# The order of the start: first pair's rows, gather, fills and constants in a language-model tower

**Trace summary.** How to read it: one execution, slowest core, us unless ns; L and a number is a source line. 1 busy time by engine, 2 the same in 40 slices (tenths; PEclk the granted TensorE clock), 3 DMA queues, 4 the chain that set the end, 5 groups by cost and what they waited for, 6 DMA issues and landing times.

```text
span 1477.8 us, 25659 instructions
## 1 busy us (share of the span) xinstructions
PE 1320.9 (89%) x8082; PEld 599.4 (41%) x8144; DVE 1106.1 (75%) x2348; ACT 762.3 (52%) x1191; POOL 655.3 (44%) x1245
## 2 busy tenths in 40 slices
PE   0556879999999999999999999999999999999988
PEld 0324344434344444444353444444443534333322
DVE  2446677887888788888878888888888787747444
ACT  0332637374655646473746556464737465453432
POOL 5467547636363644536363636445363433321000
PEclk9657979999999999999999999999999999999989
DMA  5003021202030201202030202011020202020000
GB/s 126 8 8 55 4 47 27 38 9 57 10 55 1 59 5 34 28 19 44 8 55 8 55 1 58 5 34 28 19 44 8 50 9 49 10 49 9 1 8 8
DMA packets 39908, 42.58 MB, mean 29 GB/s; under 512 B 23040, under 2 KB 33664, under 8 KB 38272
## 3 DMA queue, kind: packets, MB, share of 16 engines
q1 hardware_dynamic: 35760, 37.71, 11.1%
q0 software_dynamic: 4096, 4.20, 3.6%
HBM read 27.87 MB, written 14.02 MB: 28 GB/s over the span
## 4 chain that ended last, share of the span: by engine, by line
PE 58%; DVE 20%; issue 8%; ACT 5%; POOL 2%; DVEq 1%; ACTq 0%; POOLq 0%
PE psum L552 55%; DVE hh L1289 4%; DVE nm L1164 3%; PE psum L558 2%; ACT pr L915 2%; DVE xg L1282 1%; PE psum L644 1%; POOL x L1327 1%; DVE st L1006 1%; DVE st L1004 1%; DVE dlt L1088 1%; DVE uT L1057 1%; DVE t L1159 1%; DVE mt L1105 1%; DVE mt L1129 1%
## 5 line engine op out<-in xcount | busy, mean ns | idle before, releaser
L1289 DVE TENSOR_TENSOR hh<-psum,sl 128x1024 f32<-128x1024 f32 x192 | 234.3, 1221 | 119.1 <-ACT sl L951 56.2
L951 ACT ACTIVATE sl<-psum 128x1024 f32<-128x1024 f32 x192 | 196.4, 1023 | 219.9 <-PE psum L552 206.0
L1164 DVE TENSOR_REDUCE nm<-psum 128x1 f32<-128x384 f32 (+3 forms) x352 | 210.5, 636 | 31.9 <-PE psum L552 31.1
L552 PE MATMUL psum<-xh,w 64*128 64x512 f32 x768 | 218.5, 642 | 9.2 <-DVE x L1190 5.7
L552 PE MATMUL psum<-xg,w 64*64 64x512 f32 (+1 forms) x1024 | 207.3, 617 | 4.9 <-DVE hh L1289 3.3
L915 ACT ACTIVATE pr<-psum 128x512 f32<-128x512 f32 (+1 forms) x352 | 171.8, 565 | 43.7 <-PE psum L552 42.4
L552 PE MATMUL psum<-hh,w 128*64 128x512 f32 x768 | 189.7, 601 | 0.0
L552 PE MATMUL psum<-maskb,identb 128*128 128x128 bf16 (+2 forms) x704 | 172.5, 245 | 9.2 <-issue 4.6
L1327 POOL DMA_INDIRECT x<-in_table,idxc x128 | 123.4, 964 | 41.9 <-issue 39.1
L552 PE MATMUL psum<-ks,qs 128*128 128x128 bf16 (+3 forms) x482 | 110.5, 301 | 9.8 <-DVE nm L1164 7.5
L552 PE MATMUL psum<-qs,ks 128*128 128x512 bf16 (+2 forms) x352 | 105.1, 346 | 14.5 <-ACT pr L915 8.1
(11 more groups left out here) (224 smaller groups left out, 2299.5 us busy)
## 6 DMA issues: line engine op xcount, KB each, us to landing
qs<-qscr SPq DMA_DIRECT2D x32, 256.0 KB
qscr<-qp SPq DMA_DIRECT2D x16, 384.0 KB, 2.5
qs<-qscr SPq DMA_DIRECT2D x32, 128.0 KB
out<-ot SPq DMA_DIRECT2D x32, 128.0 KB, 2.0
kscr<-kp SPq DMA_DIRECT2D x16, 192.0 KB, 2.7
ks<-kscr SPq DMA_DIRECT2D x16, 192.0 KB
x<-in_table,idxc POOLq DMA_INDIRECT x128, 3.4
ks<-kscr SPq DMA_DIRECT2D x16, 128.0 KB
```

The lines of the kernel that those rows point to most:

```text
L552: return pe.matmul(out, lhsT, rhs, start=start, stop=stop, **k)
L951: act.activation(sl[:, u % 2, :, :], h1pair, ACT.Silu).then_inc(s["silu"], 1)
L1164: dve.tensor_reduce(out=nm[:, t, b * NH + h:b * NH + h + m], in_=sring[u % 2][:, 0:m * w].rearrange("p (h w) -> p h w", w=w), axis=AX, op= ...
L1289: tt(out=hh[:, k % 3, :, :], in0=h3pair, in1=sl[:, k % 2, :, :], op=ALU.mult).then_inc(s["hh"], 1)
```

**Starting point.**

| | us |
|---|---|
| time, median of 3 | 1479.11 |
| the profiled execution's own time | 1479.69 |
| its span | 1477.8 |
| PE busy | 1320.9 (89%) |
| DVE busy | 1106.1 (75%) |
| POOL busy | 655.3 (44%) |
| last constant (`sele`) landed, first cast of it starts at | 23.05 |
| ScalarE's first table load, at 29.11, takes | 1.28 |
| first matmul starts at | 37.04 |
| indirect gather, median from issue to landing | 3.4 |

**Reference program.**

```python
h = layer_slice[input_ids]                 # gather of 64-wide rows, layer 3 of a 32000 x 512 table
h = h + attn(layernorm(h))                 # q, k, v, gates = x @ W + b; scan over 512 steps
h = h + ffn(layernorm(h))                  # rmsnorm, causal attention with rope, top 2 of 8 experts

def _layernorm(x, axis=-1, eps=1e-05):
    m = jnp.mean(x, axis=axis, keepdims=True)
    v = jnp.var(x, axis=axis, keepdims=True)
    return (x - m) / jnp.sqrt(v + eps)
```

**Modification.** The indices of the first pair (8 of 128 columns) are turned into rows first, the other 120 columns behind them. POOL fills only `half3`, then waits for the first pair's rows, issues its eight gathers, and makes the other eight fills behind these, ahead of its next step `g2.0`. The three expert weights (`w1`, `w3`, `w2`) leave the 24 constants; SyncE issues them when the first gather has landed, and TensorE waits for them at its first expert step, `h0.0`. ScalarE runs a one-column `Square` at the very start and waits for the constants at `g4.0` instead of ahead of everything; VectorE does so at `g6.0`, where it also makes the casts that stood ahead of the fill. `self32`, the place into which `sele` is loaded, moves from `ab[:, 0]`, which `g1` writes, to `ab[:, 1]`.

```diff
-LOADS = 24
+LOADS = 21
+LATE_LOADS = 3
-ROW_STEPS = 6
+ROW_STEPS = 6 * 2
-        self32 = ab[:, 0, 0:NE * D]
+        self32 = ab[:, 1, 0:NE * D]
...
             sp.dma_start(self32, a["sele"]).then_inc(loaded, 16)
+            sp.wait_ge(s["x0"], full("x0", 0))
+            for dst, name in ((w1, "w1"), (w3, "w3"), (w2, "w2")):
+                sp.dma_start(dst[:, :, :], a[name]).then_inc(experts_in, 16)
...
                 if step == "h0":
+                    if not later(n):
+                        pe.wait_ge(experts_in, 16 * LATE_LOADS)
...
         @block.scalar
         def _(_e):
-            act.wait_ge(loaded, 16 * LOADS)
+            act.wait_ge(cleared, 1)
+            act.activation(warm[:, :], half3[:, 0:1], ACT.Square).then_inc(warmed, 1)
...
                 if step == "g4":
+                    if not later(n):
+                        act.wait_ge(loaded, 16 * LOADS)
...
-            fx, fn = kT[:, 0:NP * G], qT[:, 0:NP * G]
-            row(dve.tensor_copy(out=fx, in_=idx[:, :]))
+            for part in (slice(0, G), slice(G, NP * G)):
+                fx, fn = kT[:, part], qT[:, part]
+                row(dve.tensor_copy(out=fx, in_=idx[:, part]))
...
-            dve.wait_ge(loaded, 16 * LOADS)
-            link(dve.tensor_copy(out=sele[:, :], in_=self32))
...
+            def constants():
+                dve.wait_ge(loaded, 16 * LOADS)
+                link(dve.tensor_copy(out=sele[:, :], in_=self32))
...
                 if step == "g6":
+                    if not later(n):
+                        constants()
...
         @block.gpsimd
-            presets = 0
-            for ap, v in ((qs[96:P, :, :], 0.0), (ks[96:P, :, :], 0.0), (va[:, :, :, :], 0.0), (wT[:, :, :], 0.0),
-                          (wdec[:, :], 1.0), (mext[:, 0:1], 0.0), (half3[:, :], 1.5),
-                          (ks[96:96 + PIECES, :, :], 1.0), (va[:, :, :, HD:HD + 1], 1.0)):
-                presets += 1
-                pool.memset(ap, v).then_inc(cleared, 1)
-                pool.wait_ge(cleared, presets)
-            pool.wait_ge(rows, ROW_STEPS)
+            pool.memset(half3[:, :], 1.5).then_inc(cleared, 1)
+            pool.wait_ge(cleared, 1)
+            def clear():
+                presets = 1
+                for ap, v in ((wdec[:, :], 1.0), (mext[:, 0:1], 0.0), (va[:, :, :, :], 0.0), (wT[:, :, :], 0.0),
+                              (qs[96:P, :, :], 0.0), (ks[96:P, :, :], 0.0), (ks[96:96 + PIECES, :, :], 1.0),
+                              (va[:, :, :, HD:HD + 1], 1.0)):
+                    presets += 1
+                    pool.memset(ap, v).then_inc(cleared, 1)
+                    pool.wait_ge(cleared, presets)
...
                 if step == "f0":
+                    if not later(n):
+                        pool.wait_ge(rowed, ROW_STEPS // 2)
+                    if type(n) is int and n == 1:
+                        pool.wait_ge(rowed, ROW_STEPS)
...
                     for g in range(G):
                         pool.indirect_dma_start(
...
+                    if not later(n):
+                        clear()
```

More of the change, by code:

```diff
@@ L95, in tower @@
         hw = sb("hw", [P, T])
+        warm = sb("warm", [P, 1])
         pad = sb("pad", [P, 1])
@@ L364, in tower @@
         idx_in = ctx.enter_context(nc.semaphore("idx_in"))
-        rows = ctx.enter_context(nc.semaphore("rows"))
+        rowed = ctx.enter_context(nc.semaphore("rows"))
+        experts_in = ctx.enter_context(nc.semaphore("experts_in"))
+        warmed = ctx.enter_context(nc.semaphore("warmed"))
         cleared = ctx.enter_context(nc.semaphore("cleared"))
@@ L504, in _ @@
                               (ibias, "ibias"), (nscale, "nscale"), (ln1, "ln1"), (ln2, "ln2"), (wq, "wq"),
-                              (wk, "wk"), (wv, "wv"), (wo, "wo"), (ropeq, "ropeq"), (ropek, "ropek"), (rw, "rw"),
-                              (w1, "w1"), (w3, "w3"), (w2, "w2")):
+                              (wk, "wk"), (wv, "wv"), (wo, "wo"), (ropeq, "ropeq"), (ropek, "ropek"), (rw, "rw")):
                 sp.dma_start(dst if type(dst) is bass.AP else dst[(slice(None),) * len(dst.shape)],
@@ L967, in row @@
                 steps += 1
-                ins.then_inc(rows, 1)
-                dve.wait_ge(rows, steps)
+                ins.then_inc(rowed, 1)
+                dve.wait_ge(rowed, steps)
             dve.wait_ge(idx_in, 16)
-            fx, fn = kT[:, 0:NP * G], qT[:, 0:NP * G]
-            row(dve.tensor_copy(out=fx, in_=idx[:, :]))
[L974 to L978, removed]
+            for part in (slice(0, G), slice(G, NP * G)):
+                fx, fn = kT[:, part], qT[:, part]
+                row(dve.tensor_copy(out=fx, in_=idx[:, part]))
+                row(ts(out=fn, in0=fx, scalar1=0.0, scalar2=float(VOCAB), op0=ALU.is_lt, op1=ALU.mult))
+                row(tt(out=fx, in0=fx, in1=fn, op=ALU.add))
+                row(ts(out=fx, in0=fx, scalar1=0.0, scalar2=float(VOCAB - 1), op0=ALU.max, op1=ALU.min))
+                row(ts(out=fx, in0=fx, scalar1=float(HIDDEN // D), scalar2=float(LAYER), op0=ALU.mult, op1=ALU.add))
+                row(dve.tensor_copy(out=idx[:, part], in_=fx))
             assert steps == ROW_STEPS, steps
@@ L986, in link @@
                 dve.wait_ge(cast, casts)
-            dve.wait_ge(loaded, 16 * LOADS)
-            link(dve.tensor_copy(out=sele[:, :], in_=self32))
[L990 to L997, removed]
+            def constants():
+                dve.wait_ge(loaded, 16 * LOADS)
+                link(dve.tensor_copy(out=sele[:, :], in_=self32))
+                link(dve.tensor_copy(out=identb[:, :], in_=ident[:, :]))
+                link(dve.tensor_copy(out=maskb[:, :], in_=maskf))
+                link(tt(out=bi[:, 0:1], in0=bias[:, 3:4], in1=ibias[:, :], op=ALU.add))
+                link(ts(out=bi[:, 0:1], in0=bi[:, 0:1], scalar1=0.1, scalar2=None, op0=ALU.mult))
+                link(ts(out=bi[:, 1:2], in0=bias[:, 4:5], scalar1=-1.0, scalar2=None, op0=ALU.mult))
+                assert casts == CASTS, casts
+                dve.wait_ge(cleared, 9)
             def body(step, n):
```

**Predicted.** The prediction took the first pair's serial chain up to POOL's Newton steps as the bound: Newton at 25.2 instead of 32.52 us moves the end 7.3 us earlier, to 1471.8 us, 8 times in 10 between 1469.8 and 1474.8.

**After the run.** Run time stayed within half a per cent, down by 0.32%.

| | before | after |
|---|---|---|
| time, median of 8 | 1479.26 us (1478.63 to 1481.42) | 1475.03 us (1473.70 to 1475.41) |
| ratio | | 0.9968, 95% interval 0.9957 to 0.9978 |
| span of the profiled execution | 1477.8 us | 1473.1 us |
| first matmul starts at | 37.04 us | 29.61 us |

The kernel is 4.2 us faster. The start gained more than that: TensorE's first matmul comes 7.43 us earlier, but the end only 4.7 us earlier in the two profiled executions.

A forecast was written before the change was run, and what follows sets the result against it.

The forecast's parts named there:

- The gather starts 6.9 us earlier.: POOL's first gather: six small row steps end near 3.8 us, so it starts near 4.7 instead of 11.56 us.
- It lands by 17.0 us.: First gather's landing: last issue near 13.6 to 14.6 us, then the page's median of 3.4 us, instead of 6.9 us.
- The fills end near 24.5 us, and VectorE's small operations wait for them, so Newton starts at 25.2 us.: POOL and VectorE before Newton: eight fills take 9.9 us behind 14.6; Newton starts near 25.2 instead of 32.52, 7.3 us earlier.
- The end moves by as much as the first Newton step.: Whole kernel: everything behind the first pair's serial chain waits in fixed order, so the end shifts equally, 7.3 us.
- The granted clock might turn against it.: TensorE's clock in the fill: low-clock work costs more than the 7.3 us gained, about 1483 us; slower 0.03.

**Why the prediction was right in direction and too large in size.**

The forecast was 1471.8 us, 7.3 us less than before; the kernel took 1475.03 us, 4.2 us less than the 1479.26 us measured beside it. That is about the small end of the forecast's range, which began at a gain of 4.3 us, and no term of the sum accounted for what took the rest away. The cause of the gain is the shorter chain up to the first pair's Newton steps, which brought TensorE's first matmul from 37.04 to 29.61 us. The main cause of the gain being no larger is the hardware loop, in which each pass took 81.62 us instead of 81.36 us.

**The gather starts 6.9 us earlier.** It starts at 4.95 instead of 11.56 us, 6.6 us earlier. Right to 0.3 us. With the fills put ahead of it again, the first matmul fell back to 32.59 us, so this order is worth 2.98 us on top of the rest of the change.

**It lands by 17.0 us.** The first reduction, which waits for it, started at 19.40 us, 2.4 us late. The forecast had set 3.4 us behind 13.6 us, the earlier of its two estimates for the last issue. From the last issue at 13.90 us it took 5.5 us, with other constants still landing until 17.08 us. With the fills ahead of it the gather was issued at 20.74 us, behind all of these constants, and took 3.5 us; with the expert weights among the first constants again it took 9.4 us, and the first matmul came at 31.86 us. That the other constants made up the 5.5 us is argued from these times; no run moved them alone. The median over a whole kernel was the wrong price for the landing at the start, but the fills covered the error.

**The fills end near 24.5 us, and VectorE's small operations wait for them, so Newton starts at 25.2 us.** It started at 25.04 us. Two eight-column operations of VectorE took 0.61 and 1.57 us and ended within 0.04 us of a POOL fill. The Trainium skill, "SBUF — State Buffer", section "SBUF: two separate sides", calls the port pair that VectorE and GpSimd share an exclusive lock, held for a whole instruction. The trace agrees: 1.57 us instead of 0.17. Not every operation waits: one with two inputs kept its 0.69 us beside the same fills.

**The end moves by as much as the first Newton step.** This is the step that failed: the first Newton step came 7.5 us earlier, the end 4.7 us in the profiled executions. Splitting the row computation in two put six more VectorE operations ahead of the loop. VectorE stalls by some 0.12 us at two places of each pass, and these places moved along the code. After the change they stand 128 records of the trace apart: ahead of an expert product that TensorE waits for (0.30 us instead of 0.16 from the operation in front of it) and ahead of a small operation of the attention's row maxima (0.41 instead of 0.29): 0.26 us in each pass, 2.07 us in the eight passes compared. Three kernels show that it is the place:

| kernel | eight passes, us | time, us | kernel before in the same comparison, us |
|---|---|---|---|
| before | 650.87 | 1479.26 | |
| after | 652.94 | 1475.03 | 1479.26 |
| after, rows in one pass of six operations | 650.93 | 1472.93 | 1480.33 |
| before, six one-column operations more | 652.86 | 1482.00 | 1480.33 |
| after, six one-column operations more | 650.95 | 1472.36 | 1480.33 |

With the six row operations taken back the gain was 7.4 us; with six useless ones added to the change it was 8.0 us; the same six in the kernel before made it 1.7 us slower. The kernel with the rows in one pass and the one with six operations added to the change both begin their loop some 6 to 7 us ahead of the kernel before, and keep that lead in it, which rules out the earlier start itself. From 250 to 1300 us the kernel after the change lost 3.0 us against the kernel before, and the kernel before with six operations more lost 2.9 us; the other two lost 0.2 us or less.

**The granted clock might turn against it.** It turned both ways, and the earlier start is not needed for either. The kernel before has the lower clock, 0.5 (1.2 GHz), from 206.4 to 209.8 us and from 226.8 to 230.2 us; the kernel after has 1.00 (2.4 GHz) from 196.3 us on, and there the lead rose from 6.8 to 8.45 us. Ahead of the two falls in the kernel before TensorE was busy for 2.13 and 1.35 of 3.4 us; in the same work of the kernel after it was busy for 2.20 and 1.35 of 3.4 us, and the clock did not fall. Behind the loop the kernel after has 0.50 for 6.8 us, from 1302.2 us, and the kernel before for 3.4 us, from 1308.9 us, and the lead fell from 5.46 to 4.17 us. The kernel before with six small operations more, which starts no earlier, gained 1.6 us at the first place and lost 1.25 us at the second in the same way. In the loop the clock was 1.00 in both.

So of the lead of 7.43 us at the first matmul, 0.6 us were lost by 206 us, 1.6 gained with the clock, 3.0 lost in the loop, 1.3 lost with the clock behind it and 0.5 gained at the end, which leaves 4.7 us. What stays open is the first 0.6 us, and why the clock changed where it did. In the kernel with one row pass, one wait of another kind cost about as much as the clock had given it: a VectorE copy of seven columns ended 0.04 us behind the third of three POOL operations in a row, after 3.17 us instead of 0.60, and the lead fell from 7.7 to 5.8 us.

**What to carry to other kernels.**

Price a shorter start by its slowest remaining branch: here the gather, its landing under other loads, and POOL's fills ended within a few us of each other, so that no single part was worth the whole 7.43 us. A change ahead of a hardware loop also moves the loop's code: compare the time of one pass, first of all where the lead at the start and the gain at the end differ. If a pass became longer with the same source, a few harmless operations more or less ahead of the loop are a quick test, and here worth 0.26 us a pass.

**What the runs showed of the hardware.**

VectorE's stream of instructions had, in each pass of the loop, two places with a stall of some 0.12 us, 128 trace records apart in the kernel after. Six more operations ahead of the loop moved these places four and six records toward the start of the pass. In the kernel before they stood at register instructions: one came 0.236 us behind the instruction in front of it, 0.115 us after the change, while the `hh` operation of 1.22 us ran; the other came 0.256 us behind, 0.126 us after the change, while an operation of 0.69 us ran. There the stall cost nothing; on an operation with nothing running ahead of it, it was paid in full. Another 128 records further on, no start in the pass differs between the kernels, so that these runs do not show the stall to recur at that spacing.

In the loop no arrival of code from memory goes with it. The DMA queues of the kernel after between 420 and 1140 us (packets, MB, share of time) list no instruction queue:

```profile
q1 hardware_dynamic: 17423, 17.84, 11.3%
q0 software_dynamic: 2304, 2.36, 3.7%
```

The Trainium skill, "Runtime: NRT & Kernel Launch", section "Instruction fetch mechanics", speaks of blocks of 256 instructions and says that crossing a boundary is "mostly hidden". Here two places 128 records apart on VectorE were hidden or paid by what ran at that moment. Whether they are such boundaries, and what the engine does in that time, no run here shows.
